# A Mamba-2 layer with an expert layer behind it: full-precision matmuls of a step gathered in one block, the pipeline one tile deeper, both rows written out

## The chip, the cores and the metric

The kernel runs on one core of a Trainium2 chip. The metric is the device time of one execution in microseconds (us), the median over several runs.

## The reference

The input is two rows (batch entries) of 512 tokens with 512 features. Each row goes through a layer normalisation and a Mamba-2 block, whose result is added to the row; a second normalisation and a linear layer with eight low-rank experts (two chosen per token) follow. What matters here is the Mamba-2 block: 128 heads of 64 channels (8192 channels), 8 groups, chunks of 128 tokens.

```python
proj = hidden_states @ in_proj_w.T
gate, hBC, dt = jnp.split(proj, [INTER, INTER + CONV_DIM], axis=-1)
# hBC: depthwise convolution over 4 tokens, silu, split into hs, B, C
X = (hs * dt[..., None])                        # chunked
Gm = jnp.einsum('bclhn,bcshn->bclsh', Cc, Bc)
M = Gm * Lmat.transpose(0, 2, 3, 4, 1)          # decay inside a chunk
Y_diag = jnp.einsum('bclsh,bcshp->bclhp', M, X)
states = jnp.einsum('bclhn,bclhp->bchpn', B_decay, X)
# states are carried from chunk to chunk, Y_off = C @ previous state, scaled
y = (Y_diag + Y_off).reshape(b, L, H, P) + D_res
xg = scan_out * jax.nn.silu(gate)
xr = xg.reshape(b, L, G, INTER // G)
xr = xr * jax.lax.rsqrt(jnp.mean(xr * xr, axis=-1, keepdims=True) + EPS)
return normed @ out_proj_w.T
```

## The kernel before

Channels lie on partitions and the 512 tokens of a row in the free dimension. The 8192 channels are cut into 64 tiles of 128 channels (two heads each). Tile n belongs to the chunk-group `g = n % 8` of B and C and uses the buffers of parity `q = n % 2`. Eight consecutive tiles make a group for the root-mean-square normalisation.

Each of the five engines has an instruction stream of its own, written out by hand, and semaphores order them. An outer loop over the two rows (`Fori(0, NB)`, lines 244, 334, 393, 583 and 874) is a loop on the chip: at its end every engine jumps back. In a row there is first a phase that builds the tables of the time step, of B, C and of their products (`bc_steps`, line 212, twelve steps, with a loop of two iterations on the chip for the middle ones), then `steps` (line 202): 66 calls of each engine's `step(tp, ta, tb, tc)` for the tiles n+2, n+1, n and n-1. At the row's end all engines drain and wait for one another (`row_end`, line 228).

What happens to a tile:

- Its weights (gate and hs parts, 512 KB) arrive by DMA in `wraw`. Line 486 (ScalarE) rounds them to the fp32r type (`whi`), line 356 (GpSimd) takes the remainder (`wlo`); a product is then three fp32r matmuls per 128 inputs. The output weights go the same way (lines 511 and 372).
- TensorE projects hs into `bank_a` and the gate into `bank_c`, 12 fp32r matmuls of 512 columns each (line 860).
- The convolution is one operation of ScalarE (line 459, which writes `u`) and three of VectorE (line 635, `tap`), then silu on ScalarE (line 526).
- TensorE transposes hs (four fp32 matmuls, line 869, into `bank_d`). ScalarE scales the transposed pieces into `x_dec` (six operations) and `x_dt` (eight), line 467.
- VectorE scans the decays (line 693, `fall_off`, once per head) and multiplies them with the products of B and C (line 698, `mix`), which gives `m_t`.
- TensorE, in fp32: the chunk states (line 994, three matmuls that the profile counts as six, into `bank_b`), the product within the chunk (line 951, `y_diag`: eight matmuls with 64 columns of weights each, counted as 16), the product with the carried states (line 960, `project_state`, again six).
- ScalarE copies the first state (line 514) and VectorE carries it through the chunks (line 675, `carry`).
- VectorE forms y (lines 722, 729 and 737), multiplies it with the silu of the gate (line 745; the silu is ScalarE's line 519), ScalarE and VectorE split the result (lines 530 and 757), and TensorE multiplies it with the output weights: 12 fp32r matmuls into `acc` (lines 973 to 975, `project_out`).
- Squares of y are summed over a group: ScalarE squares (line 501), GpSimd adds (line 364). With the last tile of a group TensorE sums over the channels (line 1016, `bank_a`), VectorE and GpSimd make the factor (lines 751 and 378), and VectorE adds the scaled sum to the row (line 683, `join_group`).

The order on TensorE in one step before is: hs of tile n+1, states of n, output of n-1, carried states of n, within-chunk product of n, gate of n+1, transposes of n+1. So fp32r and fp32 work alternate three times in a step. SyncE issues all DMAs from a queue of its own: weights two tiles ahead, output weights, and the decays of a tile broadcast to all partitions (`fade_row`, `sdo`).

A wait names a tile, and its value is computed from the loop's register:

```python
def done(eng, name, tile, k=1, each=1):
    eng.wait_ge(s[name], tile.before * each + (k + CREDIT.get(name, 0)))
```

## Time and profile before

| | |
|---|---|
| median of 3 runs | 1747.52 us (1746.89 to 1752.12) |
| profiled execution | 1744.96 us, its span 1743.2 us |
| mean granted TensorE clock | 0.988 of full speed |
| TensorE busy | 1671.0 us, 96% of the span |
| VectorE busy | 1399.9 us, 80% |
| ScalarE busy | 1067.1 us, 61% |
| GpSimd busy | 684.0 us, 39% |
| DMA | mean 121 GB/s |

The profiled execution's own time is 1.8 us above its span, and 2.6 us below the median. Matmuls overlap in time in the listing, so the distance of their starts, or the chain of waits, gives what one costs. In the profile PE is TensorE, PEld its weight loads, DVE VectorE, ACT ScalarE, POOL GpSimd and SP SyncE; "issue" is waiting for nothing that the profile shows. Instructions of one kind in a run are merged (x6, x12) with the time from the first start to the last end.

### The profile page before, as it was taken

The page shows a single profiled execution, that of the slowest core. Times are in us where ns is not written, and L with a number is a line of the kernel's source. Part 1 is how long each engine was busy: PE and PEld are TensorE (multiplying, and loading weights), DVE is VectorE, ACT ScalarE, POOL GpSimd, SP SyncE. Part 2 cuts the span into 40 slices and gives each one's busy share as a digit, 9 for nine tenths or more (in the row PEclk, how much of TensorE's full clock was granted, in tenths as well). Part 3 has the DMA queues.
Part 4 walks back from the last instruction along what each step waited for, and adds up shares of the span by engine and source line. Part 5 has one row for each costly group of instructions (what it writes and reads, how often), then busy time and mean ns, then how long its engine had stood idle before and what let it go on. Part 6 is the DMA issues. An engine that isn't in the chain of part 4 may idle for free.

```text
span 1743.2 us, 31390 instructions
## 1 busy us (share of the span) xinstructions
PE 1671.0 (96%) x9720; PEld 1363.5 (78%) x9720; DVE 1399.9 (80%) x2400; ACT 1067.1 (61%) x2960; POOL 684.0 (39%) x424
## 2 busy tenths in 40 slices
PE   6989999999999999999688999999999999999977
PEld 5778888888888888887577888888888888888865
DVE  5888888888888888888568888888888888888875
ACT  4656666666666666666365666666666666666640
POOL 2324434443444344433222443444344434443420
PEclk9999999999999999999899999999999999999989
DMA  3344544454445444443123454445434444455411
GB/s 122 98 125 131 137 134 121 131 137 137 121 129 137 138 120 129 136 138 83 53 71 127 132 137 133 123 131 137 139 119 129 137 138 120 129 137 139 110 50 49
DMA packets 101532, 211.14 MB, mean 121 GB/s; under 512 B 13552, under 2 KB 30576, under 8 KB 101232
## 3 DMA queue, kind: packets, MB, share of 16 engines
q1 hardware_dynamic: 101360, 209.06, 41.9%
q8 instruction: 81, 1.33, 0.3%
q14 instruction: 91, 0.75, 0.1%
HBM read 205.87 MB, written 3.15 MB: 120 GB/s over the span
## 4 chain that ended last, share of the span: by engine, by line
PE 92%; DVE 4%; issue 2%; ACT 1%; DMA 0%; DVEq 0%; POOL 0%; POOLq 0%; ACTq 0%
PE bank_c L860 22%; PE bank_a L860 22%; PE bank_d L951 8%; PE acc L973 7%; PE acc L974 7%; PE acc L975 7%; PE bank_b L960 6%; PE bank_b L994 5%; PE bank_d L869 3%; PE acc L860 3%; PE bank_b L860 1%; PE bank_a L1016 1%; PE acc L869 1%; DVE stats L562 1%; DVE fade L624 0%
## 5 line engine op out<-in xcount | busy, mean ns | idle before, releaser
L356 POOL TENSOR_TENSOR wlo<-wraw,whi 128x1024 fp32r<-128x1024 f32 x128 | 306.8, 2397 | 804.5 <-ACT whi L486 804.5
L635 DVE SCALAR_TENSOR_TENSOR u<-bank_a,par,u 128x511 f32<-128x511 f32 (+2 forms) x384 | 285.8, 744 | 195.9 <-ACT u L459 195.7
L530 ACT ACTIVATE y_split<-yg,par 128x512 fp32r<-128x512 f32 x128 | 92.7, 724 | 497.1 <-DVE yg L745 497.1
L693 DVE TENSOR_TENSOR_SCAN fall<-fade_row,ident 128x512 f32<-128x512 f32 x256 | 311.4, 1216 | 0.5 <-DVE g_res L664 0.5
L860 PE MATMUL bank_a<-xhi,whi 128*128 128x512 f32 x544 | 227.5, 418 | 6.0 <-DVE y L649 6.0
L467 ACT ACTIVATE x_dt<-bank_d,dt_tok 128x64 f32<-128x64 f32 x1024 | 227.8, 378 | 0.0
L973 PE MATMUL acc<-wo_split,y_split 128*128 128x512 f32 x512 | 212.2, 415 | 7.6 <-DVE y_split L757 7.6
L860 PE MATMUL bank_c<-xhi,whi 128*128 128x512 f32 x512 | 216.6, 423 | 0.0
L860 PE MATMUL bank_a<-xlo,whi 128*128 128x512 f32 x544 | 215.1, 395 | 0.0
L860 PE MATMUL bank_a<-xhi,wlo 128*128 128x512 f32 x544 | 214.8, 395 | 0.0
L860 PE MATMUL bank_c<-xhi,wlo 128*128 128x512 f32 x512 | 203.2, 397 | 0.0
L860 PE MATMUL bank_c<-xlo,whi 128*128 128x512 f32 x512 | 202.3, 395 | 0.0
L974 PE MATMUL acc<-wo_split,y_split 128*128 128x512 f32 x512 | 201.6, 394 | 0.0
L975 PE MATMUL acc<-wo_split,y_split 128*128 128x512 f32 x512 | 201.5, 394 | 0.0
L698 DVE TENSOR_TENSOR m_t<-fall,g_res 128x512 f32<-128x512 f32 x256 | 179.4, 701 | 0.1
L467 ACT ACTIVATE x_dec<-bank_d,decay 128x64 f32<-128x64 f32 x768 | 168.9, 316 | 10.2 <-PE bank_d L869 10.2
L372 POOL TENSOR_TENSOR wo_split<-woraw,wo_split 128x512 fp32r<-128x512 f32 x128 | 164.8, 1287 | 1.3 <-ACT wo_split L511 1.3
L364 POOL TENSOR_TENSOR sqacc<-sqacc,sq 128x512 f32<-128x512 f32 x112 | 144.7, 1292 | 40.3 <-ACT sq L501 40.3
L951 PE MATMUL bank_d<-m_t,x_dt 128*64 128x128 f32 x2048 | 141.8, 281 | 0.0
L486 ACT ACTIVATE whi<-wraw 128x1024 fp32r<-128x1024 f32 x128 | 139.4, 1089 | 0.0
L960 PEld LDWEIGHTS bank_b<-c_res,state 128*128 128x128 f32 x768 | 96.0, 191 | 45.2 <-DVE state L675 44.6
L960 PE MATMUL bank_b<-c_res,state 128*128 128x128 f32 x768 | 119.1, 291 | 8.1 <-DVE state L675 8.1
(238 smaller groups left out, 3163.8 us busy)
## 6 DMA issues: line engine op xcount, KB each, us to landing
wraw<-in_wmain_dram SPq DMA_DIRECT2D x128, 512.0 KB, 6.3
fade_row<-fade_scratch SPq DMA_DIRECT2D x256, 256.0 KB, 5.2
woraw<-in_wo_dram SPq DMA_DIRECT2D x128, 256.0 KB, 6.5
sdo<-exp_acs_scratch SPq DMA_DIRECT2D x256, 96.0 KB, 2.8
wraw<-in_wbc_dram SPq DMA_DIRECT2D x16, 512.0 KB, 3.5
xacc<-in_x_dram SPq DMA_DIRECT2D x2, 1024.0 KB, 6.4
out_dram<-xacc SPq DMA_DIRECT2D x8, 256.0 KB, 2.0
c_res<-in_wbase_dram SPq DMA_DIRECT2D x1, 1024.0 KB, 5.3
```

Source lines behind the costliest of these rows:

```text
L356: v.tensor_tensor(wlo[:, tp.q].rearrange("p a k c -> p (a k c)"), wraw[:, tp.q, :], whi[:, tp.q].rearrange("p a k c -> p (a k c)").bitcast ...
L372: v.tensor_tensor(wo_split[:, tb.q, 1], woraw[:, tb.q, :], wo_split[:, tb.q, 0].bitcast(F32), ALU.subtract).then_inc(s["wo_lo"], 1)
L467: last = v.activation(out[:, c, ch], bank_d[:, c * P + i * HD:c * P + (i + 1) * HD], ACT.Copy, scale=head_column(table, tile, c, i))
L635: v.scalar_tensor_tensor(out=u[:, lag:T], in0=bank_a[:, 0:T - lag], scalar=hp[:, 0, TAP3 - lag:TAP3 - lag + 1], in1=u[:, lag:T], op0=ALU.m ...
L693: v.tensor_tensor_scan(fall[:, i], fade_row[:, ta.q, i], ident4[:], 0.0, ALU.mult, ALU.add)\
L698: v.tensor_tensor(m_t[:, ta.q, i], chunks(fall[:, i]), g_res[:, ta.g], ALU.mult)\
L860: last = v.matmul(out, a(k), c(k), start=start and k == 0 and j == 0, stop=stop and k == KC - 1 and j == 2)
L951: last = v.matmul(bank_d[i * HD:(i + 1) * HD, c * P:(c + 1) * P], x_dt[:, c, i * HD:(i + 1) * HD], m_t[:, tb.q, i, c, :], start=True, stop ...
L960: last = v.matmul(bank_b[:, c * P:(c + 1) * P], state[:, c - 1, :], c_res[:, tb.g, c * P:(c + 1) * P], start=True, stop=True)
L973: v.matmul(acc[t][:], yhi[:, tok], wohi, start=tc.g == 0, stop=False)
L974: v.matmul(acc[t][:], yhi[:, tok], wolo, start=False, stop=False)
L975: last = v.matmul(acc[t][:], ylo[:, tok], wohi, start=False, stop=tc.g == NG - 1)
```

## The change

The loops over the rows, and the small one in the table phase, are written out, so that every wait has a constant value. The pipeline is one tile deeper: a step works on the tiles k+4 (`tq`, its weights are rounded), k+3 (`tp`, the remainder is taken and hs is projected), k+2 (`ta`, convolution, gate, decays), k+1 (`tx`, transposes and scaling), k (`tb`, states and y) and k-1 (`tc`, output). There are 67 calls per row in place of 66. On TensorE the four kinds of fp32 work come first (states, within-chunk product, transposes, carried states), then the three fp32r products. The transposes and the first chunk's state go through `bank_c`, the sums of squares through `bank_d`. ScalarE rounds weights at the end of a step, and GpSimd takes the remainder as its first work of the next call of `step`. On VectorE both carries come first, then taps and y; the decays of a tile (two scans, two products) come last, and the second product follows its scan directly. SyncE asks for `fade_row` one tile earlier.

```diff
-        def steps(eng, b, step):
...
-            for n in range(-1, NTILE + 1):
-                at(0, n, False)
+        def steps(b, step):
+            for k in range(-2, NTILE + 1):
+                tiles = [Tile(b, k + d) if 0 <= k + d < NTILE else None for d in (4, 3, 2, 1, 0, -1)]
+                step(*tiles)
...
-            with pool.Fori(0, NB) as b:
+            for b in range(NB):
...
+                def split_weights(tp):
+                    done(pool, "w_hi", tp.i)
+                    if tp.n >= 2:
+                        done(pool, "gate_pe", tp.i - 2)
...
+                def step(tq, tp, ta, tx, tb, tc):
+                    if tp and tp.n >= 2:
+                        split_weights(tp)
                     if tc:
...
                             v.tensor_tensor(sqacc[:], sqacc[:], sq[:], ALU.add).then_inc(s["sq_acc"], 1)
...
```

ScalarE's step after:

```diff
+                def step(tq, tp, ta, tx, tb, tc):
+                    if ta and ta.n >= 1:
+                        done(act, "silu", ta.i - 1)
+                        first_tap(ta)
                     if tb:
+                        done(act, "state_pe", tb.i, 2, 1)
+                        v.activation(state[:, 0, :], bank_c[:, 0:P], ACT.Copy).then_inc(s["state_first"], 1)
...
                         v.activation(wo_split[:, tb.q, 0], woraw[:, tb.q, :], ACT.Copy).then_inc(s["wo_hi"], 1)
+                    if tx:
...
+                        done(act, "tr_pe", tx.i)
+                        by_head(x_dec, decay, tx, NS).then_inc(s["x_dec_done"], 1)
+                        by_head(x_dt, dt_tok, tx, NT).then_inc(s["x_dt_done"], 1)
+                    if ta:
...
+                        done(act, "conv", ta.i, 3)
+                        v.activation(hs[:, ta.q, :], u[:], ACT.Silu).then_inc(s["silu"], 1)
+                    if tb:
+                        done(act, "y_gated", tb.i)
+                        v.activation(y_split[:, tb.q, 0], yg[:], ACT.Copy,
+                                     scale=par[:, tb.n, NORMW:NORMW + 1]).then_inc(s["y_hi"], 1)
...
                             v.activation(sq[:], yg[:], ACT.Square).then_inc(s["y_sq"], 1)
                     if ta:
+                        done(act, "gate_pe", ta.i)
+                        v.activation(sg[:, ta.q, :], bank_c[:], ACT.Silu).then_inc(s["sgate"], 1)
+                    if tq and tq.n >= 2:
+                        round_weights(tq)
```

VectorE's step after:

```diff
+                def step(tq, tp, ta, tx, tb, tc):
+                    conv = ta and ta.n >= 1
...
                     if tb:
+                        carry(tb, 1)
+                        carry(tb, 2)
+                    if conv:
                         tap(ta, 1)
                     if tb:
+                        done(dve, "ydiag_pe", tb.i)
...
+                                               op0=ALU.mult, op1=ALU.add).then_inc(s["y_skip"], 1)
+                    if conv:
                         tap(ta, 2)
...
+                        v.tensor_tensor(y2[:], bank_b[:, P:T], sdo[:, tb.q, :], ALU.mult).then_inc(s["y_off"], 1)
+                    if conv:
                         tap(ta, 3)
...
+                        v.tensor_tensor(y1[:, P:T], y1[:, P:T], y2[:], ALU.add).then_inc(s["y_sum"], 1)
...
+                        v.tensor_tensor(yg[:], y1[:], sg[:, tb.q, :], ALU.mult).then_inc(s["y_gated"], 1)
...
+                    if tc and tc.g == NG - 1:
+                        done(dve, "ssq_pe", tc.group)
+                        v.tensor_scalar(ms[:], bank_d[:, 0:NT], 1.0 / (NG * P), EPS, ALU.mult, ALU.add)\
+                            .then_inc(s["ms_done"], 1)
                     if ta:
                         fall_off(ta, 0)
...
                                                op0=ALU.mult, op1=ALU.subtract).then_inc(s["y_lo"], 1)
                     if ta:
+                        mix(ta, 0)
+                        fall_off(ta, 1)
                         mix(ta, 1)
                     if tc and tc.g == NG - 1:
...
                         join_group(range(NT))
```

TensorE's step after:

```diff
+                def project_input(tb):
+                    done(pe, "x_dec_done", tb.i)
+                    done(pe, "x_dt_done", tb.i)
+                    if tb.n:
+                        done(pe, "y_off", tb.i - 1)
+                    for c in range(NS):
+                        last = v.matmul((bank_b if c else bank_c)[:, c * P:(c + 1) * P], b_res[:, tb.g, c, :],
+                                        x_dec[:, c, :], start=True, stop=True)
+                        if c in (0, NS - 1):
+                            last.then_inc(s["state_pe"], 1)
...
+                def step(tq, tp, ta, tx, tb, tc):
                     if tb:
+                        if tx:
+                            done(pe, "sgate", tx.i)
...
+                        project_input(tb)
+                        y_diag(tb)
+                    if tx:
...
+                        done(pe, "silu", tx.i)
+                        done(pe, "sgate", tx.i)
+                        if tb:
+                            done(pe, "state_first", tb.i)
+                        transposes(hs[:, tx.q, :], bank_c).then_inc(s["tr_pe"], 1)
                     if tb:
                         project_state(tb)
+                    if tc:
...
+                        project_out(tc)
+                        if tc.g == NG - 1:
+                            squares(tc)
+                    if ta and ta.n:
+                        done(pe, "x_dt_done", tx.i)
+                        project_gate(ta)
+                    if tp:
+                        done(pe, "conv", tp.i - 1, 3)
+                        project_hs(tp)
```

## Rows read from the trace of the kernel before

**Rows 1.** The page: the chain that ended last, shares of the span.

```profile
PE 92%; DVE 4%; issue 2%; ACT 1%; DMA 0%; DVEq 0%; POOL 0%; POOLq 0%; ACTq 0%
```

**Rows 2.** The chain of waits, one step: start, length in us, what.

```profile
501.37 2.80 PE bank_a L860 x12
504.17 0.67 PE bank_b L994 x6
...
507.59 0.82 PE bank_b L960 x6
508.41 1.02 PE bank_d L951 x16
509.43 3.00 PE bank_c L860 x12
```

**Rows 3.** Waits, whole span: us in total, times, longest.

```profile
PEld bank_b L960 <- DVE state L675: 44.6, 122, 4.2
...
PEld bank_c L860 <- issue: 19.5, 112, 0.3
...
PEld bank_a L1016 <- issue: 2.4, 14, 0.2
```

**Rows 4.** Timeline of TensorE, transposes: start, length, [idle before <- releaser].

```profile
106.64 0.60 PE L869 MATMUL bank_d<-ident,hs 128*128 128x128 f32 x4
...
117.99 0.60 PE L869 MATMUL bank_d<-ident,hs 128*128 128x128 f32 x4
...
199.40 0.60 PE L869 MATMUL bank_d<-ident,hs 128*128 128x128 f32 x4
...
477.86 0.60 PE L869 MATMUL bank_d<-ident,hs 128*128 128x128 f32 x4
```

**Rows 5.** Timeline of ScalarE in one step.

```profile
515.97 0.81 ACT L459 ACTIVATE u<-bank_a,par 128x512 f32<-128x512 f32 x1
...
517.15 0.31 ACT L514 ACTIVATE state<-bank_b 128x128 f32<-128x128 f32 x1
517.31 1.79 ACT L467 ACTIVATE x_dt<-bank_d,dt_tok 128x64 f32<-128x64 f32 x8
518.88 0.71 ACT L519 ACTIVATE sg<-bank_c 128x512 f32<-128x512 f32 x1
...
526.00 1.09 ACT L486 ACTIVATE whi<-wraw 128x1024 fp32r<-128x1024 f32 x1
```

**Rows 6.** Timeline of VectorE: a carry without taps, and a group's join.

```profile
828.78 0.98 DVE L675 SCALAR_TENSOR_TENSOR state<-state,chunk_decay,bank_b 128x64 f32<-128x64 f32 x4 [0.93 <-ACT state L514]
...
479.62 2.72 DVE L683 SCALAR_TENSOR_TENSOR xacc<-acc,rms,xacc 128x512 f32 x4
```

**Rows 7.** Windows: us, busy of PE, PEld, DVE, ACT, POOL, clock, DMA, GB/s.

```profile
836.60:840.80 4.20, 4.13 (x13) 3.26 (x14) 3.27 (x12) 0.00 (x0) 1.87 (x2) 0.67 0.00 0
...
100.30:103.40 3.10, 3.10 (x23) 2.54 (x23) 2.29 (x3) 0.63 (x1) 0.00 (x0) 0.58 0.03 8
...
500.00:511.50 11.50, 11.50 (x69) 9.36 (x69) 9.32 (x17) 7.52 (x22) 4.88 (x3) 1.00 0.41 132
```

**Rows 8.** Timelines of VectorE and GpSimd at the first row's start.

```profile
95.45 2.72 DVE L698 TENSOR_TENSOR m_t<-fall,g_res 128x512 f32<-128x512 f32 x1
...
95.26 2.36 POOL L356 TENSOR_TENSOR wlo<-wraw,whi 128x1024 fp32r<-128x1024 f32 x1 [9.39 <-ACT whi L486]
```

**Rows 9.** Timeline of VectorE, first instruction after each row's end.

```profile
851.31 1.92 DVE L586 TENSOR_SCALAR m_t<-xacc,mean,rstd 128x512 f32 x4 [5.09 <-issue]
...
1686.85 1.91 DVE L774 TENSOR_SCALAR m_t<-xacc,mean,rstd 128x512 f32<-128x512 f32 x4 [0.40 <-DVEq L230]
```

**Rows 10.** Timeline of TensorE at a row's end and start.

```profile
827.50 0.94 PE L994 MATMUL bank_b<-x_dec,b_res 128*128 128x128 f32 x6 [1.73 <-ACT x_dec L467]
...
836.66 0.50 PE L973 MATMUL acc<-wo_split,y_split 128*128 128x512 f32 x1 [3.79 <-DVE y_split L757]
...
100.31 1.25 PE L960 MATMUL bank_b<-c_res,state 128*128 128x128 f32 x6 [4.04 <-DVE state L675]
```

More of the change, by code:

```diff
@@ new lines, in at_least, with done, bc_steps @@
+        def at_least(eng, name, value):
+            if value > 0:
+                eng.wait_ge(s[name], value)
+        def done(eng, name, i, each=1, part=None):
+            if i >= 0:
+                eng.wait_ge(s[name], i * each + (part or each))
+        def steps(b, step):
+            for k in range(-2, NTILE + 1):
+                tiles = [Tile(b, k + d) if 0 <= k + d < NTILE else None for d in (4, 3, 2, 1, 0, -1)]
+                step(*tiles)
+        def bc_steps(b, step):
+            for j in range(-2, NG + 2):
+                gp, g, h = (j + d if 0 <= j + d < NG else None for d in (2, 0, -2))
+                step(gp, g, h, j, b * (NG // 2) + (j + 2) // 2)
@@ L299, in _ @@
+                steps(b, step)
+            sp.wait_ge(s["phase"], NB * 4)
             sp.dma_start(w_small[:, :, P:SMALL], wrouter_d).then_inc(s["small_in"], 16)
@@ L376, in step @@
                     if tc and tc.g == NG - 1:
-                        pool.wait_ge(s["ms_done"], tc.group + 1)
+                        done(pool, "ms_done", tc.group)
                         v.tensor_tensor(rms[:], ms[:], neg_half[:], ALU.pow).then_inc(s["rms_done"], 1)
-                bc_steps(pool, b, bc)
-                steps(pool, b, step)
+                bc_steps(b, bc)
+                steps(b, step)
                 row_end(pool, b)
@@ L392, in _ @@
             v.activation(wdt_hi[:], wdt_raw, ACT.Copy).then_inc(s["wdt_ready"], 1)
-            with act.Fori(0, NB) as b:
+            for b in range(NB):
                 for t in range(NT):
@@ L582, in _ @@
             dve.wait_ge(s["x_in1"], 16)
-            with dve.Fori(0, NB) as b:
+            for b in range(NB):
                 dve.wait_ge(s["ln_rstd"], b + 1)
@@ L732, in step @@
[L732 to L744 removed]
+                        done(dve, "y_off", tb.i)
@@ L873, in _ @@
             pe.wait_ge(s["wdt_ready"], 4)
-            with pe.Fori(0, NB) as b:
+            for b in range(NB):
                 for t in range(NT):
@@ new lines, in squares, with step @@
+                def squares(tc):
+                    done(pe, "sq_acc", tc.i)
+                    done(pe, "y_skip", min(tc.n + 1, NTILE - 1) + tc.i - tc.n)
+                    for t in range(NT):
+                        last = v.matmul(bank_d[:, t:t + 1], sqacc[:, t * P:(t + 1) * P], ones[:, 0:1],
+                                        start=True, stop=True)
+                    last.then_inc(s["ssq_pe"], 1)
+                def step(tq, tp, ta, tx, tb, tc):
+                    if tb:
+                        if tx:
+                            done(pe, "sgate", tx.i)
+                        if tb.n == 0:
+                            pe.wait_ge(s["bc_g_done"], b * NG + NG)
+                        if tc and tc.g == 0 and tc.n:
+                            done(pe, "ms_done", tc.group - 1)
+                        project_input(tb)
+                        y_diag(tb)
+                    if tx:
+                        if tx.n == 0:
+                            pe.wait_ge(s["bc_b_done"], b * NG + NG)
+                        done(pe, "silu", tx.i)
+                        done(pe, "sgate", tx.i)
+                        if tb:
+                            done(pe, "state_first", tb.i)
+                        transposes(hs[:, tx.q, :], bank_c).then_inc(s["tr_pe"], 1)
@@ L1007, in step @@
                     if tb:
                         project_state(tb)
-                        y_diag(tb)
-                    if tc and tc.g == NG - 1:
-                        done(pe, "sq_acc", tc)
-                        if ta:
-                            done(pe, "conv", ta, 3, 3)
-                        for t in range(NT):
-                            last = v.matmul(bank_a[:, t:t + 1], sqacc[:, t * P:(t + 1) * P], ones[:, 0:1],
-                                            start=True, stop=True)
-                        last.then_inc(s["ssq_pe"], 1)
```

373 lines of the change are left out of this document (124 added, 249 removed).

## The prediction

> **What bounds the kernel now.** I read the page first. Its chain of waits is 92% TensorE, and no other engine has more than 4% [rows 1]: work moved between the other engines is worth nothing by itself, and only three things can shorten the kernel: less time of TensorE per tile, fewer waits inside a step, and shorter gaps at the ends of the rows.
>
> Then the chain of waits in a steady step [rows 2]. It has 12 matmuls of the hs projection in 2.80 us, the states in 0.67, the output product (the distance from 504.84 to 507.59) in 2.75, the carried states in 0.82, the within-chunk product in 1.02 and the gate projection in 3.00; the rest of the step of 11.50 is 0.44 for the transposes. Two things stand out. The six matmuls of the carried states take 0.15 longer than the six of the states, which have the same shape; and the gate's twelve take 0.20 longer than hs's twelve.
>
> The list of waits says why [rows 3]. The first is a wait for VectorE's carry: 122 waits of the weight loads, 44.6 us, of which the chain keeps 0.15 a step. The second is "issue" of 0.17 behind the within-chunk product, 112 times. The same 0.17 stands behind that product 14 times where the sums of squares, an fp32 operation, follow it. So it belongs to leaving the matmuls with 64 columns of weights, and not to going from fp32 to fp32r. At the other two places where fp32r follows fp32 nothing is lost: hs behind the transposes takes 12 times 0.233, and the output product behind the states takes no more than its 12 times 0.229.
>
> The starts of the transposes confirm the size [rows 4]. The first full step of the row, whose carry is in time, lasts 117.99 - 106.64 = 11.35; three groups of eight steps last 477.86 - 199.40 = 278.46, or 92.82 each.
>
> **The steady step after.** TensorE has the same instructions, so what counts is whether each finds its data. I lay the step out from S, the end of the hs projection before it.
>
> TensorE: states to 0.67, within-chunk product to 1.69, its exit to 1.89, transposes to 2.33, carried states to 3.00, output to 5.75, gate to 8.55, hs to 11.35.
>
> ScalarE [rows 5]: the first tap starts at 0.04, and the next instruction 0.66 later (515.97 to 516.63 for the one that stood behind it before; an estimate from the 0.81 of the row less the usual overlap). The copy of the first state so runs from 0.70 to 1.01. The transposes, at 1.89, have 0.9 to spare against it. Its fourteen scaling operations start at 2.37; eight take 1.57 from start to start, so fourteen take 2.75 and end near 5.3. The gate, which overwrites their bank, wants to start at 5.75: 0.4 to spare. The silu of the gate starts at 8.59, and the rounding 0.55 later, at 9.14 to 10.23.
>
> VectorE [rows 6]: the carry starts at 1.04 and takes 0.98, so it is done at 2.02. The carried states come at 2.33: the wait of 0.15 is gone with 0.25 to spare, because the within-chunk product and the transposes now stand ahead of them. Everything VectorE does in a step is 9.32 us (the last of [rows 7]); the carries side by side add about 0.1, and the last product directly behind its scan 0.1. It is done with the second product at 10.5, against 12.0, where the next within-chunk product wants it: 1.5 to spare. The y of the tile (fp32r remainder) is done at 8, three steps of TensorE's list ahead of its use in the next step.
>
> GpSimd is busy 4.88 us a step in three operations (2.4, 1.3 and 1.3). It gets the rounded weights at 10.3 and is through at 4.0 of the next step; hs needs them at 8.55. DMA: every transfer is asked for one step or more ahead of its use, the latest being the decays, asked for at 9.8 and read 1.7 steps later. In the step SyncE's queue stands in front of the weights of tile k+4 with the wait for the remainder of k+2, long over. Nothing is late.
>
> So a step is 11.35, as the first one before. Where nothing hides the seams (three fp32r to fp32 changes and back become one) I take zero, by the 0.233 above. The bounds: below, 0.09 for each of two seams, since the first fp32r matmul behind fp32 is that much longer than the others when measured by itself; above, 0.15, if a wait as long as the old one comes at the same place.
>
> At a group's end the sums of squares cost 0.90 (a group lasts 0.82 more than eight steps of 11.50; the step behind it is 0.08 shorter). After the change VectorE waits for them in the middle of its step and starts the two scans 0.57 later, then joins the group for 2.72 [rows 6], and comes to the next carry at about 13.7, or 1.4 into that step. The carried states wait about 0.1. A group is then 8 x 11.35 + 0.90 + 0.10 = 91.80 against 92.82: 1.02 less, times 16 groups = **16.3 us**.
>
> **Row turn.** After the first row VectorE's next instruction waits 5.09 for "issue", after the second, where the code goes straight on, 0.40 [rows 9]. All engines are done at the row's end in both. With the rows written out nobody jumps back: **4.7 us**, once. The bounds are 0 and 4.7; I take the whole, since the second row's end is the same code without a jump.
>
> The Trainium skill ("Runtime: NRT & Kernel Launch", Instruction fetch mechanics) says that a taken jump to code outside the sequencer's small window has to fetch it first, and that straight code is fetched ahead. By that rule the 4.7 goes entirely; if the wait were something of the row's end itself, none of it would. The row above is on the rule's side.
>
> **End of a row.** Before, the last tile has nothing beside it [rows 10]: TensorE waits 1.73 for the scaled pieces and 3.79 for the last y, and behind that pause eight of the twelve output matmuls run at the half clock, the window shows 0.67 and 4.20 us for what takes 2.75 (the first of [rows 7]), so 1.45 more, and 0.3 in the sums. That is 7.3 lost. After, the scaling of the last tile lies beside the output of tile 61, and the output of tile 62 lies behind the last within-chunk product. The last y then takes from the end of the carried states (2.6 into the last full step) 0.5 + 0.6 + 0.7 + 0.75 + 0.75 = 3.3, the output of 62 covers 2.7: 0.6 is left, too short for the clock. VectorE's statistics for the next normalisation come first and delay the factor by 0.4. Gain 7.3 - 1.0 = 6.2, twice: **12.4 us**.
>
> **Start of a row.** Before, TensorE waits 4.04 for the carry [rows 10] and runs 3.1 us at 0.58 of the clock (the middle one of [rows 7]), 1.6 more. After, it waits about 3.1, from the end of the first transposes to the fourteenth scaling operation (first tap 0.8, scaling 2.8, less 0.45), and the clock may fall as before. Besides the first steps have no output product and last 8.6, less than VectorE's 9.5, so that VectorE starts late, and GpSimd's first remainders fall on its products (below). I take **1 us** gain for both rows, between -5 and +6.
>
> **Sum:** 16.3 + 4.7 + 12.4 + 1 = 34.4. The profiled execution would be 1744.96 - 34.4 = 1710.6. The median lies 2.6 above it: **1713 us**.
>
> **Rivals.**
>
> *GpSimd in VectorE's way behind each group.* One row shows the two engines excluding each other: the product at 95.45 should take 0.68 and takes 2.72, ending 0.55 after GpSimd's 2.36 are over [rows 8]. In the steady step it is the second product, from 9.86 to 10.5, that meets GpSimd's remainder, asked for at 10.3. It has started by then, so GpSimd waits 0.2 and nothing is lost. Behind a group VectorE is 0.4 late: the product starts at 10.2, GpSimd asks at 10.4. If GpSimd comes first, the product ends at 13.4, the within-chunk product wants it at 12.1, and 1.3 is lost: 14 times, 18 us, 1731.
>
> *No gain in the step.* The carry needs ScalarE's first tap and copy, in series. If this path is 0.4 longer than I count, the old wait is back: 1713 + 16 = 1729.
>
> *Slower: GpSimd in the way in the steady step.* The same exclusion, but in the steady state. It decides when VectorE reaches its second product 0.45 later than I count (or ScalarE rounds 0.45 earlier). Then the product ends at 13.4 in place of 10.5, TensorE loses 1.4 in front of the within-chunk product, and thereby falls behind VectorE, so that the next step is free and the one after meets it again: 64 times 1.4 = 90 us, 1803. For it: the row, and a margin of 4% of a step. Against it: the margin must fail in each second step, and VectorE's order is counted from its own rows.
> The Trainium skill ("SBUF — State Buffer", Who interferes with whom) speaks against the change here: a VectorE instruction with two inputs in SBUF and a GpSimd one that reads SBUF exclude each other wholly, and whoever comes first keeps the other out. By it the two scans, the remainder of y and both products are all exposed, not only the product that the row shows. This does not alter the sum, as the remainder is asked for while the last of them runs.
>
> *Seams or the exit cost more than I read.* If two seams at 0.09 each go, or the exit of 0.17 goes with the new neighbour, it is 23 or 22 us more: 1690.
>
> **How the numbers follow.** The forecast with its own spread, 1705 to 1721, gets 0.52; GpSimd behind each group 0.14; no gain in the step 0.12; the slower rival 0.10; the seams 0.12. The range 1700 to 1733 takes in the first three, 0.78. About 0.3%, 5 us, can be told from no change; every case but one is faster by more. I leave 0.04 for several small losses that add up to nothing: faster 0.87, same 0.04, slower 0.09.
>
> **What would show it.** Steps of 11.35 between the starts of the transposes, groups of 91.8. No weight load waiting for the carry in the steady state. The issue gap of 0.17 stays, now ahead of the transposes. VectorE's first instruction of the second row within 0.5 of the join's end. One short pause in place of two at a row's end, and no low clock in the last output product. Products of 2.4 us and more on VectorE in the steady state would show a GpSimd rival; steps alternating between 11.35 and 12.8 the slower one. Steps of 11.50 would make my main term wrong; an end of a row as long as before, the second.

## The result, and the profile after

The changed kernel takes 1735.64 us (median of 4 runs, 1734.67 to 1736.75) against 1747.2 us (median of 4, 1745.04 to 1752.12): ratio 0.993, with a 95% interval of 0.9908 to 0.9952. It is faster by 11.6 us. The prediction said 1713 and a range of 1700 to 1733: the direction came, a third of the gain came, and the time lies outside the range. The profiled execution after took 1736.75 us, its span 1734.8 us, 8.4 less than the span before; its mean granted TensorE clock was 0.989.

The page of the profile after, first the busy time of each engine, then the chain of work that ended last:

```profile
PE 1670.6 (96%) x9720; PEld 1377.5 (79%) x9720; DVE 1415.4 (82%) x2400; ACT 1099.9 (63%) x2959; POOL 699.3 (40%) x424
...
PE 91%; DVE 5%; ACT 2%; issue 1%; DMA 0%; POOL 0%; POOLq 0%; DVEq 0%; ACTq 0%
```

It is the picture of [rows 1]: TensorE has the same work and is 91% of the chain. So the time can have moved only between its matmuls. The chain of waits through one steady step after (start, duration, what), to set beside [rows 2]:

```profile
500.93 0.22 PE bank_c L915 x2
501.15 0.45 PE bank_b L915 x4
501.60 1.02 PE bank_d L926 x16
502.62 0.59 PE bank_c L836 x4
503.21 0.77 PE bank_b L935 x6
...
506.75 2.81 PE bank_c L827 x12
509.56 2.81 PE bank_a L827 x12
```

From 500.93 to 512.37, where the next states start, it is 11.44; the starts of the within-chunk product stand 11.43 apart through the row. Before it was 11.50, and 11.35 was predicted. The carried states (L935) take 0.77, which the prediction wanted at 0.67. The transposes (L836) show 0.59: about 0.43 for themselves, and the exit of 0.17 from the product before them.

The list of waits after (what waited, for what: us in total, times, longest), to set beside [rows 3]:

```profile
PEld bank_c L836 <- issue: 21.6, 126, 0.2
...
PEld bank_b L935 <- DVE state L650: 8.8, 20, 1.9
...
PE bank_c L827 <- ACT x_dt L454: 11.3, 4, 3.4
```

The exit of 0.17 stays and now stands ahead of the transposes. The wait for the carry is down from 122 times to 20. The third line is new: the gate of the first two steps of each row waits for the scaling.

Where the 8.4 us between the two spans are, read from landmarks in both traces:

| stretch | before | after | gain | predicted |
|---|---|---|---|---|
| steady steps, 16 groups | 92.82 each | 92.53 each | 4.6 | 16.3 |
| row turn | 5.09 | 0.21 | 4.9 | 4.7 |
| row end, lost per row (mean of two) | 7.6 | 4.2 | 6.9 | 12.4 |
| row start, lost per row | 6.7 | 9.0 | -4.6 | +1 |
| first time-step projection, two rows | 2.90 + 2.91 | 4.59 + 4.48 | -3.3 | not seen |

They add up to 8.5, beside 8.4 between the spans. "Lost" is the time beyond the steady lengths of the pieces of work. At a row's end, from the within-chunk product of tile 61 to the sums of squares behind the last output, the changed kernel takes 25.80 and 25.77 for 21.6 of work; the kernel before takes 30.91 and 31.92 for 23.8, as its order leaves more work behind that product. A group is the 92.53 of its steps: 12.33 with the sums of squares, 11.62 behind them, and six of 11.43.

### The profile page after: what moved, and what is told of

Read it like the earlier page. It is cut to its first block, busy times and chain, and to the rows that moved or that the text cites. A ratio compares the mean times of both kernels' runs of the same rounds, so it can differ in the third digit from the quotient of the medians.

```text
span 1734.8 us, 29053 instructions
## 1 busy us (share of the span) xinstructions
PE 1670.6 (96%) x9720; PEld 1377.5 (79%) x9720; DVE 1415.4 (82%) x2400; ACT 1099.9 (63%) x2959; POOL 699.3 (40%) x424
## 4 chain that ended last, share of the span: by engine, by line
PE 91%; DVE 5%; ACT 2%; issue 1%; DMA 0%; POOL 0%; POOLq 0%; DVEq 0%; ACTq 0%
PE bank_a L827 22%; PE bank_c L827 21%; PE bank_d L926 7%; PE acc L950 6%; PE acc L952 6%; PE acc L951 6%; PE bank_b L935 6%; PE bank_c L836 4%; PE acc L827 3%; PE bank_b L915 3%; PE bank_c L915 2%; PE bank_b L827 1%; PE acc L836 1%; PE bank_d L960 1%; DVE stats L536 1%
## 5 line engine op out<-in xcount | busy, mean ns | idle before, releaser
L331 POOL TENSOR_TENSOR wlo<-wraw,whi 128x1024 fp32r<-128x1024 f32 x128 | 321.5, 2512 | 786.9 <-ACT whi L440 786.9
L650 DVE SCALAR_TENSOR_TENSOR state<-state,chunk_decay,bank_b 128x64 f32<-128x64 f32 x512 | 120.8, 278 | 218.5 <-ACT state L466 213.8
L454 ACT ACTIVATE x_dec<-bank_c,decay 128x64 f32<-128x64 f32 x768 | 171.0, 322 | 95.6 <-PE bank_c L836 95.6
L454 ACT ACTIVATE x_dt<-bank_c,dt_tok 128x64 f32<-128x64 f32 x1024 | 227.8, 377 | 0.0
L827 PE MATMUL bank_a<-xhi,whi 128*128 128x512 f32 x544 | 218.2, 401 | 5.4 <-DVE y L623 5.4
L827 PE MATMUL bank_c<-xhi,whi 128*128 128x512 f32 x512 | 206.0, 402 | 11.3 <-ACT x_dt L454 11.3
L446 ACT ACTIVATE u<-bank_a,par 128x512 f32<-128x512 f32 x128 | 99.5, 777 | 169.4 <-PE bank_a L827 169.4
L672 DVE TENSOR_TENSOR m_t<-fall,g_res 128x512 f32<-128x512 f32 x256 | 186.2, 728 | 4.5
L503 ACT ACTIVATE sg<-bank_c 128x512 f32<-128x512 f32 x128 | 76.5, 598 | 146.2 <-PE bank_c L827 146.2
```

What stands on the lines that cost most here:

```text
L331: v.tensor_tensor(wlo[:, tp.q].rearrange("p a k c -> p (a k c)"), wraw[:, tp.q, :], whi[:, tp.q].rearrange("p a k c -> p (a k c)").bitcast ...
L454: last = v.activation(out[:, c, ch], bank_c[:, c * P + i * HD:c * P + (i + 1) * HD], ACT.Copy, scale=head_column(table, tile, c, i))
L672: v.tensor_tensor(m_t[:, ta.q, i], chunks(fall[:, i]), g_res[:, ta.g], ALU.mult)\
L827: last = v.matmul(out, a(k), c(k), start=start and k == 0 and j == 0, stop=stop and k == KC - 1 and j == 2)
```

## The experiments

The ratios below are against runs of the kernel before taken beside each experiment: their median is 1749.19 us for the first four and 1749.61 us for the last three.

### The rows written out, nothing else

The kernel before with its outer loops and the small loop of the table phase written out:

```diff
-            with eng.Fori(0, (NG - 4) // 2) as it:
+            for it in range((NG - 4) // 2):
...
-            with pe.Fori(0, NB) as b:
+            for b in range(NB):
```

> The kernel before with the loops over rows (and the small one in the table phase) written out and nothing else. Theory: the 5.09 us in which VectorE waited for nothing after the first row goes to about 0.3, the steps stay at 11.50, so 4.5 to 5 us less than before, about 1742.5. Rival: the constant waits also shorten the gap of 0.17 behind the within-chunk product, then up to 20 us less.

Measured: 1737.75 us (1734.05 to 1740.45), ratio 0.9935 (0.9919 to 0.9951). The whole change has 0.993 (0.9908 to 0.9952). The two can't be told apart: the block of fp32 work and the deeper pipeline together, as built, add nothing that can be seen beside these intervals, 3 to 4 us either way, and the first edit alone makes the gain. Its steps last 11.50 as before, so the rival (shorter gaps behind the within-chunk product) did not occur. But 11.4 us came where 4.5 to 5 were expected.

Part of that gain has nothing to do with the row turn. VectorE, GpSimd and TensorE at the start of the first row, in this kernel:

```profile
94.87 0.69 DVE L698 TENSOR_TENSOR m_t<-fall,g_res 128x512 f32<-128x512 f32 x1
...
94.97 2.80 POOL L356 TENSOR_TENSOR wlo<-wraw,whi 128x1024 fp32r<-128x1024 f32 x1 [9.55 <-ACT whi L486]
...
98.45 0.94 PE L960 MATMUL bank_b<-c_res,state 128*128 128x128 f32 x6 [2.49 <-DVE state L675]
```

In [rows 8] the product starts 0.19 behind GpSimd and takes 2.72. Here it starts 0.10 ahead of GpSimd and takes 0.69, and it is GpSimd's instruction that gets longer (2.80 for 2.36). The second row shows the same pair: 2.71 before, 0.69 here. That it is the small loop in the table phase whose removal shifts the two is likely but not shown, as both kinds of loop were written out at once. TensorE waits 2.49 for the carry in place of the 4.04 of [rows 10]. The first within-chunk product comes 2.16 earlier (99.32 for 101.48) and the step behind it lasts 11.50 for 12.58; the first row is 3.3 shorter up to its second within-chunk product, the second 1.4, if the 2.4 are set aside by which its first projection ran longer (last section). With the turn that is 4.9 + 3.3 + 1.4 - 2.4 = 7.2, beside 7.1 between the two spans. A shift of 0.3 us between two engines decided 2 us of VectorE's time.

### The rows written out and the carry first

On top of that, in the old order of TensorE: ScalarE copies the first state ahead of the first tap, and VectorE does both carries ahead of the taps.

```diff
+                    if tb:
...
+                        done(act, "state_pe", tb)
+                        v.activation(state[:, 0, :], bank_b[:, 0:P], ACT.Copy).then_inc(s["state_first"], 1)
                     if ta and ta.has_before():
...
+                    if tb:
+                        carry(tb, 1)
+                        carry(tb, 2)
                     if ta and ta.has_before():
                         tap(ta, 1)
-                    if tb:
-                        carry(tb, 1)
-                    if ta and ta.has_before():
                         tap(ta, 2)
...
```

> The kernel before, rows written out, and on ScalarE the copy of the first state ahead of the first tap, on VectorE both carries ahead of the three taps. No deeper pipeline, no gathered fp32 block. Theory (the fp32 block bought only the removal of the wait for the carry): steps fall from 11.50 to about 11.35, 16 to 18 us less than with the rows alone, about 1725, and better than the changed kernel's 1735.6. Rival (the step's 0.15 is not that wait): the steps stay at 11.50 or grow because the taps come later, about 1742.

Measured: 1723.54 us (1722.94 to 1731.23), ratio 0.9863 (0.9843 to 0.9884), with steps of 11.33 to 11.34 in the first group and 11.40 to 11.41 later. So the 0.15 of [rows 2] was the late carry, it could be had without a new order on TensorE, and in the first group a step that alternates three times between fp32r and fp32 is no longer than one that does so once. The later groups are 0.07 longer: the list of waits has it as "issue" in front of the within-chunk product, 67 times. One such place, on ScalarE, the weight loads and VectorE:

```profile
500.76 1.79 ACT L467 ACTIVATE x_dt<-bank_d,dt_tok 128x64 f32<-128x64 f32 x8
...
502.66 0.88 PEld L949 LDWEIGHTS bank_d<-m_t,x_dt 128*64 128x64 f32 x16 [0.16 <-issue]
...
503.35 1.73 DVE L694 TENSOR_TENSOR_SCAN fall<-fade_row,ident 128x512 f32<-128x512 f32 x1
```

The scaled pieces `x_dt` are the weights of that product. Here they are done at 502.55, behind the end of the load before (502.50), and the load starts 0.11 later; in the first group they are done at 145.81, ahead of that end (145.91). ScalarE comes to them without a pause from its wait for VectorE's y, and VectorE's first scan takes 1.73 for 1.22 in these steps, with GpSimd at work beside it. So the likely cause of the 0.07 is again a producer of weights that comes late; no run tests it.

### The change, with the copy first

In the changed kernel one ScalarE instruction moves ahead of its neighbour:

```diff
+                    if tb:
...
+                        done(act, "state_pe", tb.i, 2, 1)
+                        v.activation(state[:, 0, :], bank_c[:, 0:P], ACT.Copy).then_inc(s["state_first"], 1)
                     if ta and ta.n >= 1:
...
                         first_tap(ta)
                     if tb:
-
-                        done(act, "state_pe", tb.i, 2, 1)
-                        v.activation(state[:, 0, :], bank_c[:, 0:P], ACT.Copy).then_inc(s["state_first"], 1)
...
```

> The changed kernel with one edit: ScalarE copies the first state ahead of the first tap. The carry is then through about 0.5 us earlier. Theory (the carried states' weight load still waits for the carry, by 0.08 of each step): steps 11.43 become 11.35, 120 times 0.08, 9 to 10 us less, about 1726. Rival (0.08 is what four fp32 kinds in a row cost by themselves): steps stay at 11.43, 1735.6.

Measured: 1722.72 us (1721.79 to 1724.12), ratio 0.9849 (0.9834 to 0.9863): 12.9 less than the change itself. Of the 13.5 between the two spans 11.4 lie between the first and the last within-chunk products of the rows, and 1.6 in the second row's first projection, which happened to run faster (last section). With the carry in time in both, the new order (1722.72) and the old one (1723.54) can't be told apart. Here is what the 0.10 a step was. The timeline of the changed kernel (start, duration, engine, line, what; in brackets the idle time before it and what ended it), VectorE, the weight loads and TensorE:

```profile
502.01 0.98 DVE L650 SCALAR_TENSOR_TENSOR state<-state,chunk_decay,bank_b 128x64 f32<-128x64 f32 x4 [1.92 <-ACT state L466]
...
502.55 0.42 PEld L836 LDWEIGHTS bank_c<-ident,hs 128*128 128x128 f32 x4 [0.17 <-issue]
...
503.05 0.74 PEld L935 LDWEIGHTS bank_b<-c_res,state 128*128 128x128 f32 x6
...
503.05 0.93 PE L935 MATMUL bank_b<-c_res,state 128*128 128x128 f32 x6
```

And the same in the kernel with the copy first:

```profile
498.55 0.98 DVE L651 SCALAR_TENSOR_TENSOR state<-state,chunk_decay,bank_b 128x64 f32<-128x64 f32 x4 [1.62 <-PE bank_b L916]
...
499.40 0.42 PEld L837 LDWEIGHTS bank_c<-ident,hs 128*128 128x128 f32 x4 [0.17 <-issue]
...
499.79 0.75 PEld L936 LDWEIGHTS bank_b<-c_res,state 128*128 128x128 f32 x6
...
499.89 0.83 PE L936 MATMUL bank_b<-c_res,state 128*128 128x128 f32 x6
```

The carried states are the weights of these matmuls. With the copy first, their load starts 0.39 behind the start of the transposes' load, while the transposes still run, and 0.10 ahead of its own first matmul. In the changed kernel the carry ends at 502.99, the load starts at 503.05, which is 0.50 behind, and load and matmul start together; the six matmuls then take 0.93 for 0.83. The carry itself came when it was predicted, but the load wants it before the matmul does. Moving the copy changes the time of the carry and leaves TensorE's order alone, and the 0.10 goes with it. No wait in the list has this 0.10, as the load is next in line the moment the carry ends; only the length of the group of six shows it.

The step behind a group lasts 11.62 in this kernel as well. There VectorE joins the group first:

```profile
484.79 2.72 DVE L659 SCALAR_TENSOR_TENSOR xacc<-acc,rms,xacc 128x512 f32<-128x512 f32 x4
...
487.43 0.97 DVE L651 SCALAR_TENSOR_TENSOR state<-state,chunk_decay,bank_b 128x64 f32<-128x64 f32 x4
...
488.45 0.94 PE L936 MATMUL bank_b<-c_res,state 128*128 128x128 f32 x6
```

The carry ends at 488.40 and the matmuls start at 488.45, 0.68 behind the transposes (487.77) for the usual 0.49, with the 0.10 of the late load on top.

### The first two gates from another bank

The changed kernel's gate waits at the start of a row because the transposes and the gate share `bank_c`. On top of the kernel before this one, the first two tiles' transposes go to free banks, and the gates wait only for the bank's last reader.

```diff
-                        transposes(hs[:, tx.q, :], bank_c).then_inc(s["tr_pe"], 1)
+                        transposes(hs[:, tx.q, :], acc[2 + tx.n] if tx.n < 2 else bank_c).then_inc(s["tr_pe"], 1)
...
-                        done(pe, "x_dt_done", tx.i)
+                        if tx.n >= 2:
+                            done(pe, "x_dt_done", tx.i)
+                        else:
+                            done(pe, "sgate", tx.i)
```

> As b1_copy_first, and the transposes of tiles 0 and 1 of each row go to two accumulator banks that are free then, so that the gates of tiles 1 and 2 need not wait for fourteen scaling operations. Theory (the deeper pipeline's start cost 3.36 and 2.30 us of waiting and 3.1 of half clock in each row): 5 to 7 us less per row than b1_copy_first, 10 to 14 in all. Rival (other waits end last there, the convolution above all): under 3 us per row.

Measured: 1725.18 us (1722.43 to 1726.22), ratio 0.9862 (0.9844 to 0.988); with the copy alone it was 0.9849 (0.9834 to 0.9863). No gain. In the changed kernel, the gates of the first two steps:

```profile
99.19 0.57 PE L827 MATMUL bank_c<-xhi,whi 128*128 128x512 f32 x1 [3.36 <-ACT x_dt L454]
...
111.95 0.50 PE L827 MATMUL bank_c<-xhi,whi 128*128 128x512 f32 x1 [2.30 <-ACT x_dt L454]
```

And with the banks apart:

```profile
101.94 0.50 PE L829 MATMUL bank_a<-xhi,whi 128*128 128x512 f32 x1 [2.84 <-DVE u L611]
...
119.91 1.19 PE L937 MATMUL bank_b<-c_res,state 128*128 128x128 f32 x6 [2.50 <-DVE state L652]
```

The gate no longer waits, and TensorE stops at the next thing VectorE owes it: first the taps that free hs's bank, then the carry. What sets the start is VectorE's list of work, and GpSimd has a part in that list: three of VectorE's products at each row's start take 2.66 to 2.71 there, for 0.69.

### The end of a row: GpSimd's order

On the kernel with the copy first, GpSimd takes the remainder of the output weights ahead of adding the squares in steps that have no weights to split.

```diff
+                    for part in (add_squares, split_output) if tp else (split_output, add_squares):
+                        part()
```

> As b1_copy_first, and in the last steps of a row, where GpSimd has no more weights to split, it splits the output weights before it adds the squares. Theory (at a row's end its addition of squares, started at once, keeps VectorE's products waiting: 1.79, 1.77 and 1.58 us in place of 0.69, and TensorE then waits 1.65 for the carry): that wait goes, 1.5 us per row, about 3 us less than b1_copy_first, and the products take 0.69. Rival (the long products have another cause): products as before, no change.

Measured: 1721.16 us (1720.24 to 1721.67), ratio 0.9842 (0.9825 to 0.9858), 1.6 less than with the copy alone; the intervals overlap, so that the size rests on the traces. At the end of the first row of the changed kernel, VectorE, GpSimd and TensorE:

```profile
820.40 1.56 POOL L344 TENSOR_TENSOR sqacc<-sqacc,sq 128x512 f32<-128x512 f32 x1 [4.79 <-ACT sq L499]
...
820.74 1.77 DVE L672 TENSOR_TENSOR m_t<-fall,g_res 128x512 f32<-128x512 f32 x1
...
823.40 1.31 POOL L351 TENSOR_TENSOR wo_split<-woraw,wo_split 128x512 fp32r<-128x512 f32 x1 [1.44 <-ACT wo_split L470]
...
823.67 1.58 DVE L672 TENSOR_TENSOR m_t<-fall,g_res 128x512 f32<-128x512 f32 x1
...
826.20 0.94 PE L935 MATMUL bank_b<-c_res,state 128*128 128x128 f32 x6 [1.65 <-DVE state L650]
```

And with GpSimd's order changed:

```profile
812.87 0.68 DVE L679 TENSOR_TENSOR m_t<-fall,g_res 128x512 f32<-128x512 f32 x1
...
814.73 0.69 DVE L679 TENSOR_TENSOR m_t<-fall,g_res 128x512 f32<-128x512 f32 x1
...
822.25 0.94 PE L942 MATMUL bank_b<-c_res,state 128*128 128x128 f32 x6 [0.24 <-DVE state L657]
```

In the changed kernel both of VectorE's products ran into GpSimd and took 1.77 and 1.58 (1.77 and 1.73 with the copy first); apart, they take 0.68 and 0.69. TensorE's wait for the last carry falls from 1.65 to 0.24, and the last two within-chunk products stand 5.72 apart in place of 7.62. A part comes back: the output of the last tile then waits 1.21 for y, where the copy alone had 0.87. The expectation of 3 us was half met; its cause, that GpSimd keeps the products waiting, is shown by their durations.

### The start of a row: the decays later

On the kernel with both the free banks and the new order at the end: in the first step VectorE does only the first scan of tile 0, and the rest of it in the next step behind the taps, so that the taps, for which TensorE waits, come first.

```diff
+                    if ta and ta.n == 1:
+                        first = Tile(b, 0)
+                        mix(first, 0)
+                        fall_off(first, 1)
+                        mix(first, 1)
...
-                    if ta:
+                    if ta and ta.n:
```

> As c1_end_order, the transposes of tiles 0 and 1 in accumulator banks as in b2_fill_banks, and at a row's start VectorE does the taps of tile 1 before the products of tile 0, so that GpSimd's first split no longer stands in the way of the convolution. Theory (b2_fill_banks gave nothing because hs of tile 2 then waited 3.3 us for that convolution): 3 to 6 us less per row than c1_end_order. Rival (the next wait, for the carry, takes its place): under 2 us per row.

Measured: 1717.10 us (1715.12 to 1717.35), ratio 0.9819 (0.9802 to 0.9835). It is the fastest kernel here, 1.8% faster than before and 18.5 us faster than the change. Against the kernel above (GpSimd's order) it wins 4.1; all of its runs lie below all of that kernel's. That is 2 us per row where 3 to 6 were expected. In the two traces the spans differ by 5.1, and the row starts have only 2.3 of that: 2.2 and 2.5 up to the second within-chunk product, of which 1.2 each is lost again in the step behind it. Another 1.4 is the second row's first projection, which happened to run faster, and 1.3 stand behind the last tile. The row start in it:

```profile
99.35 3.19 POOL L331 TENSOR_TENSOR wlo<-wraw,whi 128x1024 fp32r<-128x1024 f32 x1 [4.40 <-ACT whi L446]
...
100.42 2.67 DVE L680 TENSOR_TENSOR m_t<-fall,g_res 128x512 f32<-128x512 f32 x1
...
102.50 1.71 POOL L354 TENSOR_TENSOR wo_split<-woraw,wo_split 128x512 fp32r<-128x512 f32 x1
...
103.01 2.28 DVE L675 TENSOR_TENSOR_SCAN fall<-fade_row,ident 128x512 f32<-128x512 f32 x1
...
106.96 1.24 PE L948 MATMUL bank_b<-c_res,state 128*128 128x128 f32 x6 [4.77 <-DVE state L658]
...
108.43 0.63 PE L840 MATMUL bank_c<-xlo,whi 128*128 128x512 f32 x1
...
108.86 0.63 PE L840 MATMUL bank_c<-xhi,wlo 128*128 128x512 f32 x1
```

The first two waits are gone; one of 4.77 and a shorter one of 1.01 in the next step are left, both for the carry, as the rival of the expectation had it. Of the 4.77, 3 us are GpSimd's doing on VectorE: a product at 2.67 for 0.69 and a scan at 2.28 for 1.22. Behind that wait the matmuls stand 0.43 apart for 0.23, at a granted clock of 0.50 from 108.2 to 110.2 (1.2 for 2.4 GHz). There is more to be had here.

### The join in two pieces

On the kernel with the copy first: two of the four parts of the group's sum join in place, the other two behind the carries of the next step, so that the carry behind a group is not late.

```diff
+                    if tb and tc and tc.g == 0 and tc.n:
+                        join_group(range(2, NT))
...
-                        join_group(range(NT))
+                        join_group(range(2 if tb else NT))
```

> As b1_copy_first, but only two of the four parts of a group's join at the group's end, the other two behind the carries of the next step. VectorE then reaches its products 1.3 us later in that step, at 10.7 from the step's start, while GpSimd asks for its split at 10.3. Theory (the two exclude each other, as at the row's start): the second product takes 2.0 to 2.7 us in place of 0.69, TensorE waits about 1.3 for it in the step after, less the 0.29 that the earlier carry gives: 14 times 1.0, 12 to 16 us more than b1_copy_first. Rival (they don't meet in the steady state): the step behind a group falls from 11.62 to 11.33, 4 us less.

Measured: 1736.82 us (1733.99 to 1737.67), ratio 0.9931 (0.9916 to 0.9946): 14.1 slower than with the copy alone. The step behind a group is 11.34 in place of 11.62, so the carry was what made it long; but the step after it is 12.5. VectorE, GpSimd and TensorE there:

```profile
496.39 1.22 DVE L668 TENSOR_TENSOR_SCAN fall<-fade_row,ident 128x512 f32<-128x512 f32 x1
...
496.92 2.85 POOL L331 TENSOR_TENSOR wlo<-wraw,whi 128x1024 fp32r<-128x1024 f32 x1 [7.10 <-ACT whi L440]
...
497.64 2.68 DVE L673 TENSOR_TENSOR m_t<-fall,g_res 128x512 f32<-128x512 f32 x1
...
498.66 1.09 PE L929 MATMUL bank_d<-m_t,x_dt 128*64 128x128 f32 x16
...
501.26 0.94 PE L938 MATMUL bank_b<-c_res,state 128*128 128x128 f32 x6 [0.92 <-DVE state L651]
```

VectorE is 1.4 us of join later in its step, ScalarE's rounding is not, and GpSimd starts 0.72 ahead of the second product. It takes 2.68 in place of 0.69, and TensorE waits 0.92. This is the clash of the prediction's slower rival, made to happen: 1.17 per meeting, less the 0.28 won behind the group, 14 times: 12.5 of the measured 14.1. But TensorE doesn't lose it in front of the within-chunk product, where the prediction put it. That product starts at 498.66, while VectorE's is still running: VectorE works on tile `ta`, whose within-chunk product comes two steps later. What is late is the carry, which stands behind the long product in VectorE's order. The Trainium skill ("SBUF — State Buffer", Who interferes with whom) says that a VectorE instruction with two inputs in SBUF contends with a GpSimd instruction that reads SBUF, as the two engines share a port pair under an exclusive lock, and that the order of issue decides who is blocked. This case agrees from both sides: 2.68 with GpSimd first, 0.69 with VectorE first, and then GpSimd's 2.54 or 2.80 for 2.4.

## Why the prediction was wrong

**The steady step, 16.3 predicted, 4.6 measured. This is the step that failed.** The layout of the step held nearly everywhere. The carry starts 1.08 and ends 2.06 behind the states' start (1.04 and 2.02 predicted). The wait for it left the list but for 20 times. The sentence that failed is "the wait of 0.15 is gone with 0.25 to spare". It measured the carry against the start of the matmuls (2.33), but the states are these matmuls' weights, whose load starts while the transposes run. In the kernel with the copy first, counted from where the chain has the states start (497.78), the load starts at 2.01 and the first matmul at 2.11; the chain, from which the 2.33 was added up, has that matmul at 2.28. So a carry that ends at 2.06 is late. Of 0.15, 0.07 was won. With the copy ahead of the first tap, 0.3 earlier, the step is 11.33, which is the predicted 11.35, and the kernel is at 1722.7. The rival "no gain in the step" asked for a path 0.4 longer than counted; it was as long as counted and the goal was 0.3 nearer, and half of the rival came. It could have been read from the trace of before: in the step whose carry was in time, the first load of carried states stands at 113.15 and their first matmul at 113.31.

**Behind a group, 0.10 predicted, 0.19 measured** (11.62 against 11.43; 0.29 against the 11.33 of the better kernel). Same cause: the carry is late by the join, and the load wants it sooner. The sums of squares cost 0.90, as said (12.33 - 11.43).

**The seams, 0: right as far as shown.** The block with one seam does 11.33 and the alternating order does 11.33 to 11.34 in the first group; its 11.41 later stands with the late `x_dt` above, which no run has tested. The exit of 0.17 moved to the transposes, as predicted. The Trainium skill ("TensorEngine Tiling (Array Packing)", Key Properties) says "Mode switching requires drain", a mode being the way the array is divided. The trace agrees on the way out: the 0.17 behind the matmuls with 64 columns of weights stands in every order that was run, 126 times in the changed kernel.

**Row turn, 4.7 predicted, 4.9 measured: right.** VectorE's first instruction of the second row, in the changed kernel:

```profile
844.56 1.92 DVE L560 TENSOR_SCALAR m_t<-xacc,mean,rstd 128x512 f32<-128x512 f32 x4 [0.21 <-DVEq L211]
```

It waits 0.21 where [rows 9] had 5.09, and 0.21 as well with only the loops written out, so all of it was the jump, on the side of the rule on fetching ("Runtime: NRT & Kernel Launch", Instruction fetch mechanics, in the Trainium skill) that the prediction weighed.

**Row end, 12.4 predicted, 6.9 measured: mis-sized.** One short pause of 0.6 was forecast, plus 0.4. There are three (0.69 in front of the states, 1.65 for the last carry, and 0.84 for the last y), and another 1.0 a row goes in the pieces of work around them. The first and the third:

```profile
822.00 0.49 PE L915 MATMUL bank_c<-x_dec,b_res 128*128 128x128 f32 x2 [0.69 <-ACT sg L503]
...
1669.93 0.47 PE L950 MATMUL acc<-wo_split,y_split 128*128 128x512 f32 x1 [0.84 <-DVE y_split L724]
```

The clock held, as said: the last output's matmuls stand 0.23 apart. What was missed is that in the last steps, where there are no weights to split, GpSimd's adding of squares falls on VectorE's products. The prediction knew the exclusion and looked for it only against the remainder in the steady step. The experiment on GpSimd's order shows it (products 1.77 to 0.68). It took 1.4 us of the 1.65 per row off that wait, though the whole kernel won only 1.6 for both rows.

**Row start, +1 predicted, -4.6 measured: wrong, but inside its own bounds of -5 to +6.** The first wait was foreseen (3.1; it is 3.36). The second was not: the second gate also waits for the scaling, 2.30, since no output product lies ahead of it yet. And each wait is followed by a gate at half clock for most of its length: 4.45 and 4.30 in place of 2.80, with a mean granted clock of 0.61 and 0.64. What was also not seen is that 1.4 to 3.3 us of a row start before hung on the 0.19 by which GpSimd came first; the loops written out alone give them back, and the change, with its new order, gives them away again (its product at 94.61 takes 2.67).

**GpSimd as a rival: did not occur in the changed kernel's steady state.** VectorE's second product keeps ahead by 0.39 (0.45 was counted), takes 0.69, and GpSimd's remainder takes 2.54 for 2.40. The join in two pieces shows the margin was real and as narrow as stated. It also shows that the prediction had the path behind the clash wrong: "1.5 to spare" was counted to the next within-chunk product, which uses another tile's product; the next thing TensorE wants from VectorE is the carry. That the loss came out near the 1.3 and 1.4 of the prediction (1.17) is luck.

**The range** was too narrow below the gain: three terms erred on the same side, by 11.7 (steps), 5.6 (row start) and 5.5 (row end), and the slower first projections, 3.3, had no term.

## What to carry to other kernels

A producer of a matmul's weights has to be done before the weight load, and here the load started 0.10 to 0.16 us before the matmul in the listing; a plan that counts to the matmul is late, and the list of waits need not show it, but the length of the group of matmuls does. When VectorE and GpSimd are laid out by hand, every pair of two-input VectorE work and GpSimd work within half a us of each other is to be checked, at the ends of the loops too, since a shift of 0.3 us between them was worth 2 us of VectorE's time at a meeting here. And before crediting a large change, its smallest part should be run alone: here the loops written out gave 11.4 of 11.6 us, one swapped ScalarE instruction gave the next 12.9, and the new order itself about nothing.

## What the runs showed of the hardware that was not expected

The first matmuls of a row, the twelve of the time-step projection, take 2.9 us in some rows and 4.3 to 5.3 in others, with the same code; they stand 0.23 apart in the one case and 0.43 for most of their length in the other. In the second row the granted clock goes with it: 1.00 for the 2.91 before, 0.50 for the 5.28 with only the rows written out. At the start of the first row it reads 1.00 for both distances, so that there the record doesn't tell them apart. In the first and second row: 2.90 and 2.91 before, 4.59 and 4.48 after, 2.90 and 5.28 with only the rows written out, 4.54 and 2.91 with the copy first, 2.90 and 2.90 in the fastest. So 1.4 to 2.4 us per row come and go in these traces, and nothing that was seen in the kernels accounts for it; the profiled run of after had the bad case twice, 3.3 us of the missing gain between the two spans. What decides it was not found.

The exclusion between VectorE and GpSimd holds for the scan with two inputs too: 2.28 for 1.22 in the fastest kernel. It is 1.73 in the steady steps of the kernel with the old order and the carry first. In either direction the later one pays: GpSimd by 0.15 to 0.8, VectorE by up to 2.0. That fits the lengths of the instructions they wait for, 0.7 to 1.2 on VectorE and 2.4 on GpSimd.
